# A fused FFN–attention–FFN kernel: weights of the next phase fetched into columns of dead weights, next phase's first tiles prepared inside the last chunk

## The diff under test

Attention's weights are split over the columns that FFN1's last chunk no longer reads: two are fetched after step 7 of the last chunk, two after its step 15. The first attention chunk is loaded, normalized and transposed inside FFN1's last two passes of steps, and the buffers are placed anew for it. At the other end, `prep(0)` of FFN2 is drawn in 16 parts inside the eight steps of attention's last chunk; `WG` and `WU` are fetched in three pieces each, with a semaphore for each piece; the last chunk's 8 output units run inside steps 1 to 4 of FFN2's first chunk, in three PSUM banks; the last piece of `WU` and the whole of `WD` are fetched after them. The position in the ring of FFN2's hidden tiles is shifted by 8.

```diff
+    ring_base = [12]
+
+    def ring(c, p):
+
+        return (c * NP + p + ring_base[0]) % RING
...
+                    tab_tok[c] = V.did(ve.scalar_tensor_tensor(
+                        out=nm_tab[:, 2 * c:2 * c + 2], in0=ymv[:, :, 0], scalar=-1.0, in1=yyy,
+                        op0=ALU.mult, op1=ALU.mult))
...
+        if c == NC - 1 and after:
+            if p == 2:
+                clear_x.extend([PE.now(), V.now(), S.now()])
+                x_load(0)
+            if 4 <= p < 8:
+                x_norm(0, p - 4)
+            if p == 7:
+                w_load(0, PE.now(), t_store[0])
+                w_load(1, PE.now(), t_store[1])
+        if c == NC and after:
+            if p == 0:
+                w_load(2, PE.now())
+                w_load(3, PE.now())
+            if p == 1:
+                clear_v.extend([PE.now(), V.now(), S.now()])
+                x_col(0)
+            if 4 <= p < 12:
+                x_turn(0, p - 4)
...
-    ffn_phase(x_hbm, x1_hbm, no_tok, True, start_extra, gate_a, lambda pr: t_tern[2, pr], abs_free[0])
-
-
-    end_a = [PE.now(), V.now(), S.now(), G.now(), (d_st[0], d_st[0].n), (d_st[1], d_st[1].n)] + t_store
-    wk_t = at("wk", [128, 8, D], BF16, O_WG)
-    wq_t = at("wq", [128, 8, D], BF16, O_WG + 16 * KB)
-    wk2_t = at("wk2", [128, 8, D], BF16, O_WU)
...
+    end_a, clear_x, clear_v = [], [], []
+    wg_b = at("wgb", [128, 8, 2 * D], BF16, O_WG)
+    wu_b = at("wub", [128, 8, 2 * D], BF16, O_WU)
+    wk_t, wk2_t = wg_b[:, :, 0:D], wg_b[:, :, D:2 * D]
+    wq_t, wp_t = wu_b[:, :, 0:D], wu_b[:, :, D:2 * D]
...
+    XNT = [at(f"xnt{i}", [128, 8, AT + 1], BF16, a) for i, a in enumerate((O_XR + 8192, O_H + 18432))]
+    VB = [at(f"vb{i}", [128, AT], F32, O_H + 32 * KB + i * 2048) for i in range(12)]
+    TQ = [at(f"tqa{i}", [128, AT + 1], F32, O_XR + i * 2080) for i in range(3)]
+    XT = [at(f"xt{i}", [128, D], F32, O_KEEP + i * 4096) for i in range(4)]
...
-    w_tok = [dma(G, d_w[i], w[:, :, :], bass.AP(src, 0, [[D, 128], [128 * D, 8], [1, D]]), end_a)
-             for i, (w, src) in enumerate(((wk_t, wk1t), (wq_t, wq1t), (wk2_t, wk2t), (wp_t, wpt)))]
+    w_tok = [None] * 4
+
+    def w_load(i, *toks):
+        w, src = ((wk_t, wk1t), (wq_t, wq1t), (wk2_t, wk2t), (wp_t, wpt))[i]
+        w_tok[i] = dma(G, d_w[i], w, bass.AP(src, 0, [[D, 128], [128 * D, 8], [1, D]]), *toks)
+
     d_xt = [sem(f"d_xt{i}") for i in range(4)]
-    xt_free = [end_a] * 4
-    vb_free = [end_a] * 12
-    xnt_free = [end_a, end_a]
+    xt_free = [clear_x] * 4
+    vb_free = [clear_v] * 12
+    xnt_free = [clear_v, end_a]
...
-    def out_proj(c, u):
+    def out_proj(c, u, b):
         t4, hf = divmod(u, 2)
-        PE.need(free[7], w_tok[3], t_bp3, t_const, [ob_tok[c, k] for k in range(8)])
-        PE.quiet(te.matmul(out=bank(7), lhsT=on3[:, :], rhs=bp3[:, hf * 512:(hf + 1) * 512],
+        PE.need(free[b], w_tok[3], t_bp3, t_const, [ob_tok[c, k] for k in range(8)])
...
-    x_load(0)
-    x_col(0)
-    for t4 in range(4):
-        x_norm(0, t4)
-    for dc in range(8):
-        x_turn(0, dc)
...
+    ffn_phase(x_hbm, x1_hbm, no_tok, True, start_extra, gate_a, lambda pr: t_tern[2, pr], abs_free[0])
+
+    end_a += [PE.now(), V.now(), S.now(), G.now(), (d_st[0], d_st[0].n), (d_st[1], d_st[1].n)] + t_store
+
+    d_rw = [sem(f"d_rw{i}") for i in range(7)]
+    r_tok = {}
+
+    def t_load(i, k, w, c0, c1, *toks):
+        r_tok[k] = dma(SP, d_rw[i], w[:, :, c0:c1],
+                       tern_hbm[0 if w is WG else 1].ap().rearrange("p (a b) -> p a b", a=8)[:, :, c0:c1], *toks)
+
+    x2_tok = lambda ti: st_tok["x2s", ti]
     units = []
-    pend_mix = None
-    pj_last = [None] * 3
-    for s in range(NA * 8 + 3):
+    pg2 = iter(())
+    for s in range(NA * 8 + 1):
...
+            if c == NA - 1 and dc == 0:
+                dead = [PE.now()]
+                xp_free[0] = xp_free[1] = dead
+                xd_free[0] = qx_free[0] = aq_free[0] = PE.now()
+                pg2 = prep(0, x2_hbm, x2_tok)
             pj = project(c, dc)
-            pj_last = pj
+            if c == NA - 1 and dc in (3, 7):
+                h0 = 0 if dc == 3 else D
+                t_load(0 + dc // 4, ("g", dc // 4), WG, h0, h0 + D, PE.now(), t_store[0])
+                t_load(2 + dc // 4, ("u", dc // 4), WU, h0, h0 + D, PE.now(), t_store[1])
+                if dc == 7:
+                    t_load(4, ("g", 2), WG, 2 * D, 4 * D, PE.now(), t_store[0])
         un = None
         if units and s >= units[0][2]:
             un = units.pop(0)
             if un[1] % 2 == 0:
                 resid2(un[0], un[1] // 2)
-            tw = out_proj(un[0], un[1])
-        if s > 0 and s - 1 < NA * 8:
+            tw = out_proj(un[0], un[1], 7)
...
-        if s > 0 and (s - 1) % 8 == 7 and s - 1 < NA * 8:
+        if s > 0 and (s - 1) % 8 == 7 and s - 1 < NA * 8 - 1:
...
+        if c == NA - 1:
+            for _ in range((1, 2, 2, 3, 2, 2, 2, 2)[dc]):
+                next(pg2, None)
+
+    for _ in pg2:
         pass
-    ffn_phase(x2_hbm, y_hbm, x2_tok, False, lambda c, p, after: None,
-              lambda c, p: [r_tok[0], r_tok[1]] if c == 0 else None, lambda pr: r_tok[2], end_b)
+    end_b = [PE.now(), V.now(), S.now(), G.now(), (d_rw[0], 16), (d_rw[2], 16)]
+    ring_base[0] = 20
+    late_unit = {}
+
+    def last_units(c, p, after):
+
+        if c > 0 or not 1 <= p <= 4:
+            return
+        for i in range(2):
+            u = 2 * p - 2 + i
+            b = (7, 4, 5)[u % 3]
+            if not after:
+                continue
+            if u % 2 == 0:
+                resid2(NA - 1, u // 2)
+            late_unit[u] = out_proj(NA - 1, u, b)
+            out_evac(NA - 1, u, late_unit[u], b)
+        if after and p == 4:
+            t_load(5, ("u", 2), WU, 2 * D, 4 * D, PE.now(), t_store[1])
+            r_tok["d"] = dma(SP, d_rw[6], WD[:, :, :].rearrange("p a b -> p (a b)"), tern_hbm[2].ap(),
+                             t_store[2], PE.now(), end_b, [xr2_free[0], xr2_free[1]])
+
+    def gate_c(c, p):
+        if c > 0:
+            return None
+        k = min(p // 4, 2)
+        return [r_tok["g", k], r_tok["u", k]]
+
+    ffn_phase(x2_hbm, y_hbm, x2_tok, False, last_units, gate_c, lambda pr: r_tok["d"], end_b)
```

More of the change, by code:

```diff
@@ L81, in now @@
         return (self.s, self.s.n)
-def ring(c, p):
-    return (c * NP + p + 12) % RING
 def build_nc(L=4096):
@@ L386, in build_nc @@
     st_tok = {}
+    tab_tok = {}
     def prep(c, src, first_tok):
@@ L651, in down_evac @@
                     V.did(ve.tensor_copy(out=ys, in_=yyy))
-                    V.did(ve.scalar_tensor_tensor(out=nm_tab[:, 2 * c:2 * c + 2], in0=ymv[:, :, 0],
-                                                  scalar=-1.0, in1=yyy, op0=ALU.mult, op1=ALU.mult))
+                    tab_tok[c] = V.did(ve.scalar_tensor_tensor(
+                        out=nm_tab[:, 2 * c:2 * c + 2], in0=ymv[:, :, 0], scalar=-1.0, in1=yyy,
+                        op0=ALU.mult, op1=ALU.mult))
         q_at = [0, 0, 2, 2, 2, 2, 2, 2, 2, 2, 1, 0, 0, 0, 0, 0]
@@ L852, in gate_a @@
     def gate_a(c, p):
         return sum([t_tern[m, j] for m in range(2) for j in (p // 2 * 2, p // 2 * 2 + 1)], []) if c == 0 else None
-    ffn_phase(x_hbm, x1_hbm, no_tok, True, start_extra, gate_a, lambda pr: t_tern[2, pr], abs_free[0])
-    end_a = [PE.now(), V.now(), S.now(), G.now(), (d_st[0], d_st[0].n), (d_st[1], d_st[1].n)] + t_store
-    wk_t = at("wk", [128, 8, D], BF16, O_WG)
-    wq_t = at("wq", [128, 8, D], BF16, O_WG + 16 * KB)
-    wk2_t = at("wk2", [128, 8, D], BF16, O_WU)
-    o = O_WU + 16 * KB
@@ L863, in build_nc @@
[L863 to L886, removed]
@@ L887, in build_nc @@
-    XR = xp
+    end_a, clear_x, clear_v = [], [], []
[3 more added lines that the diff above has]
+    wq_t, wp_t = wu_b[:, :, 0:D], wu_b[:, :, D:2 * D]
+    OB = [at(f"ob{i}", [128, 8, AT], BF16, O_WD + i * 8192) for i in range(2)]
+    XR = [at(f"xrb{i}", [128, D], F32, O_WD + 16 * KB + i * 4096) for i in range(2)]
+    OA = [at(f"oa{i}", [128, AT + 1], F32, O_WD + 24 * KB + i * 2080) for i in range(3)]
@@ new lines, in build_nc @@
+    KB_ = [at(f"kb{i}", [128, AT], F32, O_H + i * 2048) for i in range(3)]
+    KV = [at(f"kv{i}", [128, AT], F32, O_H + 6144 + i * 2048) for i in range(3)]
+    K2 = [at(f"kk{i}", [128, AT], F32, O_H + 12288 + i * 2048) for i in range(3)]
+    EB = [at(f"eb{i}", [128, AT], F32, O_H + 18432 + 8224 + i * 2048) for i in range(2)]
+    XNT = [at(f"xnt{i}", [128, 8, AT + 1], BF16, a) for i, a in enumerate((O_XR + 8192, O_H + 18432))]
+    VB = [at(f"vb{i}", [128, AT], F32, O_H + 32 * KB + i * 2048) for i in range(12)]
@@ L900, in build_nc @@
     col_tok = {}
-    tab_tok = V.now()
     def x_load(c):
@@ L910, in x_norm @@
         ti = 4 * c + t4
-        S.need(xt_tok[c, t4], tab_tok)
+        S.need(xt_tok[c, t4], tab_tok[ti // 2])
         xt_tok[c, t4] = S.did(se.activation(out=XT[t4][:, :], in_=XT[t4][:, :], func=AF.Identity,
@@ L934, in x_col @@
         if c == 0:
```

(36 more changed lines are left out.)

## The computation

```python
# layernorm has no affine part; weights of the FFN are quantized to three values,
# its activations to 8 bits a row
x = x + 0.5 * ffn(layernorm(x))       # FFN1
x = x + attn(layernorm(x))            # attention (linear, by running sums)
x = x + 0.5 * ffn(layernorm(x))       # FFN2, same weights as FFN1

def ffn(x):
    gate = silu(bitlinear(x, w_gate))             # 1024 -> 4096
    up = bitlinear(x, w_up)                       # 1024 -> 4096
    return bitlinear(gate * up, w_down)           # 4096 -> 1024

def attn(x):                                      # four 1024 x 1024 weights
    V, K = x, exp(linear(x, Wk1, bk1))
    S = cumsum(K * V) / (cumsum(K) + 1e-6)        # along the sequence
    Q = sigmoid(linear(x, Wq1, bq1))
    O_ar = S * Q
    E = concat([0, V[1:] - O_ar[:-1]])
    K2 = sigmoid_k(linear(shifted x, Wk2, bk2))
    O_ma = cumsum(K2 * E) * q_act(shifted Q)
    return linear(O_ar + O_ma, Wproj, bproj)
```

## Where the time went without the edit

| | |
|---|---|
| time, median of 3 | 3821.8 us (3802.95 to 3982.98) |
| the profiled execution's own time, and its span | 3800.33 us, 3799.1 us |
| busy over the span | TensorE 3303.4 us (87%), VectorE 2510.1 (66%), ScalarE 1822.3 (48%), GpSimd 267.6 (7%) |
| chain of waits, by engine | TensorE 73%, VectorE 12%, ScalarE 7%, DMA 3% |
| idle of TensorE before attention's projections (L952) | 27.7 us, 15.5 of it for the weight `wk2` |
| granted TensorE clock, 1687 to 1747 us; 2358 to 2419 us | 0.55; 0.53 |
| the same, 1560 to 1640 us; 2480 to 2560 us | 1.00; 0.98 |

### Its profile

One profiled execution on the slowest core, in us unless ns is written; L12 is line 12 of the kernel. 1 busy time (PEld: TensorE's weight loads), 2 busy tenths in 40 slices (PEclk: granted clock), 3 DMA queues, 4 the chain that ended last, 5 costly groups with the idle time before them and its releaser, 6 DMA issues.

```text
span 3799.1 us, 58836 instructions; the slowest of 8 cores (3788.6 to 3799.1 us)
## 1 busy us (share of the span) xinstructions
PE 3303.4 (87%) x23511; PEld 2305.6 (61%) x23558; DVE 2510.1 (66%) x4641; ACT 1822.3 (48%) x2492; POOL 267.6 (7%) x466
## 2 busy tenths in 40 slices
PE   0066899999999999965888895599999999999998
PEld 0054577777777777732344341477777777777775
DVE  1477676666667777645999994466666666666664
ACT  4666444444444444326888872244444444444442
POOL 0000000000000000002454441000000000000000
PEclk9988999999999999987999997799999999999999
DMA  6664300100001000025222213300111010101100
GB/s 199 210 211 152 126 34 34 40 34 34 34 34 62 34 34 34 23 69 97 95 78 89 100 56 120 113 23 34 59 38 35 34 40 35 34 34 38 58 23 34
DMA packets 76223, 253.38 MB, mean 67 GB/s; under 512 B 9137, under 2 KB 9137, under 8 KB 75186
## 3 DMA queue, kind: packets, MB, share of 16 engines
q1 hardware_dynamic: 71794, 241.22, 18.3%
q0 software_dynamic: 4160, 8.39, 1.4%
HBM read 195.05 MB, written 62.91 MB: 68 GB/s over the span
## 4 chain that ended last, share of the span: by engine, by line
PE 73%; DVE 12%; ACT 7%; DMA 3%; issue 2%; SPq 1%; another core or an unknown queue 1%; POOL 0%; DVEq 0%; ACTq 0%; POOLq 0%
PE ps L618 23%; PE ps L499 21%; PE ps L491 21%; PE ps L952 4%; PE ps L1075 2%; SPq L121 1%; DMA xp<-x2s 1%; DVE hring L526 1%; PE ps L919 1%; DVE kv L997 1%; PE ps L455 1%; ACT absscr L320 1%; DVE xr L630 1%; DVE kk L1044 1%; ACT stg L320 1%
## 5 line engine op out<-in xcount | busy, mean ns | idle before, releaser
L491 PE MATMUL ps<-aq,wg 128*128 128x256 bf16 x8192 | 999.0, 276 | 57.9 <-DVE pp L513 39.3
L499 PE MATMUL ps<-aq,wu 128*128 128x256 bf16 x8192 | 986.2, 274 | 10.7 <-DVE hring L526 10.5
L618 PE MATMUL ps<-wd,hring 128*128 128x512 fp8e4 x4096 | 953.7, 381 | 24.5 <-ACT hring L595 10.5
L491 PEld LDWEIGHTS ps<-aq,wg 128*128 128x128 fp8e4 x8192 | 807.8, 99 | 228.5 <-issue 65.5
L499 PEld LDWEIGHTS ps<-aq,wu 128*128 128x128 fp8e4 x8192 | 804.9, 98 | 113.3 <-issue 15.9
L513 DVE TENSOR_TENSOR pp<-ps,cgb 128x512 f32<-128x512 f32 x512 | 351.9, 687 | 626.7 <-PE ps L491 625.0
L520 ACT ACTIVATE pp<-pp 128x512 f32<-128x512 f32 x512 | 321.7, 628 | 891.4 <-DVE pp L513 890.0
L618 PEld LDWEIGHTS ps<-wd,hring 128*128 128x128 bf16 x4096 | 400.5, 98 | 430.9 <-issue 34.6
L526 DVE TENSOR_TENSOR hring<-ps,pp 128x512 f32<-128x512 f32 x512 | 351.8, 687 | 165.5 <-PE ps L499 124.7
L530 ACT ACTIVATE pp<-hring 128x512 f32<-128x512 f32 x512 | 322.5, 630 | 286.1 <-DVE hring L526 286.1
L595 ACT CAST hring<-tq 128x512 bf16<-128x512 int32 x512 | 312.2, 618 | 162.2 <-DVE tq L585 162.0
(11 more groups left out here) (143 smaller groups left out, 2654.7 us busy)
## 6 DMA issues: line engine op xcount, KB each, us to landing
stg<-wut SPq DMA_DIRECT2D x20, 1024.0 KB, 8.1
xp<-x SPq DMA_DIRECT2D x32, 512.0 KB, 5.5
stg<-wgt SPq DMA_DIRECT2D x16, 1024.0 KB, 18.5
stg<-wdt SPq DMA_DIRECT2D x16, 1024.0 KB, 16.6
xr<-x SPq DMA_DIRECT2D x32, 512.0 KB, 5.9
x1s<-xr SPq DMA_DIRECT2D x32, 512.0 KB, 2.9
xt<-x1s SPq DMA_DIRECT2D x32, 512.0 KB, 5.8
xp<-x1s SPq DMA_DIRECT2D x32, 512.0 KB, 4.0
```

The lines of the kernel that those rows point to most:

```text
L491: last = te.matmul(out=ps[:, g_bank[k], t2 * CT:(t2 + 1) * CT], lhsT=WG[:, ic, i0:i0 + 128], rhs=aq[c % 2][:, ic, :], start=(ic == 0), sto ...
L499: last = te.matmul(out=ps[:, u_bank[k], t2 * CT:(t2 + 1) * CT], lhsT=WU[:, ic, i0:i0 + 128], rhs=aq[c % 2][:, ic, :], start=(ic == 0), sto ...
L618: last = te.matmul(out=bank(4 + hf), lhsT=hq[sl][:, i2, t2 * 128:(t2 + 1) * 128], rhs=WD[:, 2 * pr + i2, hf * 512:(hf + 1) * 512], start=( ...
```

## Forecast, written ahead of the run

VectorE was taken to pace attention and TensorE to bound FFN2's first chunk. Gains of 46 us and 82 us less 15 us of stalls made 113 us off 3803 us: 3690 us, range 3665 to 3730.

## Measured

Run time went down by 2.6%.

| | before | changed |
|---|---|---|
| median of the executions beside each other | 3812.4 us (4) | 3708.5 us (4) |
| lowest | 3802.8 us | 3705.7 us |
| profiled execution: own time, span | 3800.33, 3799.1 us | 3710.52, 3709.5 us |

The ratio of the times is 0.9739 with a 95% interval of 0.9699 to 0.9778: faster by 2.6%.

A forecast was written before the change was run, and what follows sets the result against it.

The forecast's parts named there:

- both mechanisms: At the FFN1-attention and attention-FFN2 seams: earlier weights and tiles gain 46 us; going straight from mix to gate evictions gains 82 us.
- First seam: Between FFN1 and attention: VectorE's second attention step begins near 1709 us instead of 1755.2, a gain of 46 us.
- The drain: FFN1's last down matmuls on TensorE: longer by eight transposes of 1.09 us if none hides, about 8 us, to 1694.
- The gap from the last mix: Between attention and FFN2: VectorE goes straight to the gate evictions, the first near 2329 us, 94 us earlier.
- VectorE's stalls in the last chunk: Attention's last steps: residual rows queue on SyncE behind 2 MB and 4 MB of weights; 15 us charged.
- a step of slack: In attention's last chunk: slack of about a step, taken off the 8 and 16 us of weight transfers ahead of residual rows.
- FFN2's first chunk: The eight output units, 15 us, move into this TensorE-bound chunk, less 3 us for TensorE being a step ahead.
- The head start of TensorE: In FFN2's first chunk: TensorE is a step ahead, worth 3 us.
- second seam: Between attention and FFN2: first gate eviction 94 us earlier, output units moved into FFN2's first chunk; gain 82 us.
- the strongest way to the other side: At both seams: weights and residual rows block each other in one queue, stalls use up the gain, about 3830 us.

## Looking back

### Why the prediction was right, and where its sizes were off

The kernel became faster by 2.6% (3802.8 to 3705.7 us at the lowest), because two pauses in which the engines waited for weights and for the next phase's first tiles were laid, for the most part, under work that ran anyway; no engine is given less work. The first pause gives 51 us: with the changed start of attention alone the kernel took 3750.7 us against 3801.4. The change at the second pause, between attention and FFN2, brings the rest on top of it, some 45 us (3750.7 to 3705.7). The forecast was 3690 us with 3665 to 3730; the direction and both mechanisms held.

*First seam, forecast 46 us.* It gave 53 us between the traces. The drain, FFN1's last down matmuls, was forecast to grow by 8 us for eight groups of transposes at 1.09 us, and another 6 us were allowed for the last eviction and statistics. The transposes took 0.60 us between the down matmuls, at a granted clock of 1.00 (1657.6 to 1677.4 us; it was 0.50 in the kernel before, 1706.3 to 1724.2 us), so that the drain ended only 2.5 us later, and the projections began at once, beside the last statistics. What carries it is the early fetch of attention's weights, together with the tiles: with the tiles early but the weights fetched late, TensorE waited 25.5, 9.9 and 8.6 us for three weights, and 45.5 of the 53 us were lost. The other half alone, early weights with late tiles, was not run; in the kernel before, the transposes ended near 1724 us and the wait for weights after them was 15.5 us, which speaks against its bringing the whole, but does not show it.

*The gap from the last mix (attention's last VectorE pass) to FFN2's first gate eviction, forecast to vanish.* It did: 104.6 to 0.9 us. Prep's passes were forecast to reappear in the last attention chunk with 10.4 us; VectorE was busy 81.2 us there, where the same stretch before had 71.1. That move paid little: with prep's passes run in one piece after attention instead, the kernel took 3712.2 us, 6.5 us more at the lowest, and 1.6 us more between the profiled spans.

*VectorE's stalls in the last chunk, charged with 15 us.* This is the step that was mis-sized. The chunk's waits came to 35 us, against 1 before: 23.7 us for residual rows (the rows of x that the output units add to), 7.3 for ScalarE (5.1 of it where its reciprocal stood behind a copy of prep's tile, which needed a pass of VectorE first), and some 3.6 for others, TensorE above all. The forecast named the cause, the one queue of SyncE, but took off about a step of slack (8 + 16 us less 9), and the ScalarE hand-over was not in it. At the longer wait there was no slack: SyncE first waited 4.6 us for the projections and then issued the weights, and VectorE was ready 1.4 us before the residual load was issued. And the 4 MB took 20.8 us, not 16. That the order in the queue makes the long waits is shown: with the residual rows issued ahead of the weight pieces, and nothing else changed, the waits of 4.0 and 18.5 us went and the span fell from 3709.5 to 3686.7 us (the lowest times from 3705.7 to 3687.7). ScalarE's wait of 5.1 us stayed in that run. The Trainium skill, "DMA: Bandwidth & Descriptors", section "Queues, rings and completion order", says that descriptors of one issuing engine's queue are consumed on each DMA engine in the order of its ring. The trace agrees: 512 KB landed 17.1 us after its issue when it stood behind 4 MB, with a median of 4.2 us over the whole kernel.

*FFN2's first chunk, forecast 12 us longer.* It became 20 us longer: the eight units took 16.8 us of TensorE (4.2 us a pair with its two bias matmuls, by the starts in the timeline), and the last piece of `WU`, fetched only after them, was waited for 5.6 us, a wait that the forecast did not count. The head start of TensorE that it did count, 3 us, came: its first gate matmul stood 6.6 us before the first gate eviction, 3.7 in the kernel before.

So the forecast sum was 46 + 104.6 - 10.4 - 15 - 12 = 113 us, and the traces show 53 + 103.7 - 47.1 - 19.8 = 90 us (the 47.1 are prep's passes, the waits, and 2 us of scatter in the earlier chunks); between the lowest times it is 97 us. The last chunk and FFN2's first chunk came 30 us worse than forecast and the first seam 7 us better, so a quarter of the miss was made up by an error the other way.

How the second seam's gain divides was not shown by runs. The traces allow an account. The gap of the kernel before was 39.3 us of output units (2318.2 to 2357.5 us), 42.0 us of waiting for rows behind the weights, and 22.6 us of prep. Where the changed kernel pays for each:

- The wait of 42.0 us went, but 23.7 us of waits for residual rows and 5.6 for the last piece of `WU` came. The early fetch brought some 13 us as it stands. The forecast had named such blocking in the queue as the strongest way to the other side; it came to these 29 us.
- The units, 39.3 us in a row in one PSUM bank, take 16.8 us in FFN2's first chunk: some 22 us. Not all of it is their place: in a row before FFN2, but in three banks, they took 24.5 us. That kernel took 3718.6 us, 13 us more than the changed one, with a new wait of 13.8 us of its own.
- Prep, 22.6 us, costs 10 us of passes and 7 of waits for ScalarE in the last chunk: some 5 us, near the 2 to 7 us by which the kernel with prep in one piece was slower.

With TensorE's head start of 3 us these are some 43 us, where the traces show 37 for the second seam (103.7 - 47.1 - 19.8); small waits and scatter make up the rest.

A simpler rival was not run: another order in SyncE's queue alone. In the kernel before, the fetch of `WG` and `WU` asked only for TensorE's second output unit of the last chunk, which ended at 2327.9 us, and it was issued at 2358.7, since loads and stores of the other units stood ahead of it in the queue; FFN2's first rows stood behind all 12 MB:

```profile
2357.52 0.69 DVE L1087 TENSOR_TENSOR xp<-ps,xp 128x512 f32<-128x512 f32 x1 [3.63 <-PE ps L1075]
```

```profile
2358.70 0.39 SPq L121 DMA_DIRECT2D wg<-tern  x1
2359.13 0.78 SPq L121 DMA_DIRECT2D wu<-tern  x1
2360.11 0.32 SPq L121 DMA_DIRECT2D wd<-tern  x1
2361.03 55.01 SPq L121 DMA_DIRECT2D xp<-x2s  x4
```

`WU` landed 29.0 us after its issue, at 2388.1. With the rows loaded first, prep's 22.6 us could have run beside the fetch, and the first gate matmul, at 2419.1 in that trace, could have come some 25 to 30 us earlier; this is an estimate from these rows. So how much of the second seam needs the early fetch into dead columns stays open.

### What to carry to other kernels

At a change of phase, look which columns of the old weights are dead before the last chunk ends, and start the fetch there: here 45.5 of the first seam's 53 us were lost when only the weights were fetched late. Look first whether the queue's order alone holds the data back, as it did in part at the second seam. When a large transfer is moved into a running stage, write down the order of the issuing queue and put every small load that the stage's slowest engine needs ahead of it: here that was worth 18 us by the lowest times, about a fifth of the whole change. Moving passes from a pause into a stage whose bounding engine they use gained little here, 2 to 7 us for prep; what was won were waits.

### What the runs showed of the hardware

A small load behind a large one in the same queue holds its issuer too. The issue of the residual load alone took SyncE 4.8 us behind the 4 MB, 4.4 us behind 2 MB, and 0.38 us in front of them.

The pieces came slower than whole tiles. The 4.2 MB of pieces were on their way from 2273.8 us until the last landed, 19.5 us after its issue at 2275.1: about 200 GB/s, or 214 with the residual rows that came with them. In the kernel before, 12.6 MB of whole tiles landed in about 40 us: about 310 GB/s. The DMA view counts 3264 packets for 4.72 MB around the pieces, and 864 packets for 14.16 MB around the tiles (its GB/s are means over windows of 27 and 48 us, which hold idle time):

```profile
DMA packets 3264, 4.72 MB, mean 175 GB/s; under 512 B 64, under 2 KB 2112, under 8 KB 3264
...
DMA packets 864, 14.16 MB, mean 295 GB/s; under 512 B 96, under 2 KB 96, under 8 KB 480
```

That the shorter runs of columns make the difference is suggested by these counts, and was not tried by itself; the start of a transfer also weighs more in 20 us than in 40.

The granted clock averaged 0.78 in the changed kernel's last attention chunk. After TensorE's idle stretch of 26 us there it stood at 0.52 (2301.8 to 2306.5 us), near the lower of its two levels, 1.2 GHz, and eight transposes that take 0.61 us elsewhere took 1.01 us.
